# State products and scores on both halves of the array, first convolution tap on ScalarE

## What was changed

In the token stage the state's 64 rows are used twice: the first 256 columns of a group lie on partitions 0 to 63, the second 256 on 64 to 127 (`HALVES`). Every state product becomes two matmuls of 256 columns, one per half of the array, side by side in the order of issue. Scan, decay and the scaled copy cover 128 partitions by 256 columns. The weights `w_c` are loaded to both halves. One combining instruction reads two half banks, and a pair of output tiles is written only when the pair before is combined. The first tap and the bias of the convolution move to ScalarE (`taps`), with the tap weights of a layer copied to `tap_now`. In the first attention `score` issues two batches at once, alternating between the halves; `PE_ORDER` for heads of 64 loses the units `("s", 1)` and `("s", 3)`.

```diff
...
-        w_c = k.sb("w_c", [STATE, INNER])
+        w_c = k.sb("w_c", [P, INNER])
...
-        decay = k.sb("decay", [STATE, GT])
+        decay = k.sb("decay", [P, GT // 2])
...
-        bu = k.sb("bu", [STATE, GT])
-        state = k.sb("state", [STATE, GT])
+        tap_now = k.sb("tap_now", [P, 2, KI])
+        bu = k.sb("bu", [P, GT // 2])
+        state = k.sb("state", [P, GT // 2])
...
-        b_ps = c_ps[:, 0, :]
+        b_ps = c_ps[:, 0, 0:GT // 2]
...
+        HALVES = [(slice(0, STATE), slice(0, GT // 2)), (slice(STATE, P), slice(GT // 2, GT))]
...
-            sp.dma_start(w_c[:], io["w_c"][0]).then_inc(w_c_in, 16)
+            for rows, _ in HALVES:
+                sp.dma_start(w_c[rows, :], io["w_c"][0]).then_inc(w_c_in, 16)
...
-            sp.dma_start(decay[:], io["decay"]).then_inc(consts_in, 16)
+            for rows, cols in HALVES:
+                sp.dma_start(decay[rows, :], io["decay"][:, cols]).then_inc(consts_in, 16)
...
-                sp.wait_ge(bu_full, l * GROUPS)
+                sp.wait_ge(bu_full, l * GROUPS * 2)
...
-                sp.wait_ge(c_full, l * GROUPS * KI)
-                sp.dma_start(w_c[:], io["w_c"][at(l)].rearrange("l p n -> (l p) n")).then_inc(w_c_in, 16)
+                sp.wait_ge(c_full, l * GROUPS * KI * 2)
+                for rows, _ in HALVES:
+                    sp.dma_start(w_c[rows, :], io["w_c"][at(l)].rearrange("l p n -> (l p) n")).then_inc(w_c_in, 16)
...
             def step(l, g):
                 new, mid, fin = unit(l, g, 0), unit(l, g, 1), unit(l, g, 2)
 
+                def taps(m):
+                    n, lay, grp = new
+                    if m == 0 and grp == 0:
+                        if isinstance(n, int):
+                            act.wait_ge(consts_in, 16 * CONSTS)
+                        act.drain()
+                        act.activation(tap_now[:, 0, :].unsqueeze(1), conv_w[:, at(lay), :, TAPS - 1], ACT.Copy)
+                        act.activation(tap_now[:, 1, :].unsqueeze(1), conv_b[:, at(lay), :], ACT.Copy)
+                        act.drain()
+                    if m == 0:
+                        after(act, d_full, (n - 2) * 2 + 2)
+                    after(act, xp_full, n * 2 * KI + 2 * m + 1)
+                    act.activation(u[:, grp % 2, m, :], xp_ps[:, m % 2, :], ACT.Identity, scale=tap_now[:, 0, m:m + 1],
+                                   bias=tap_now[:, 1, m:m + 1]).then_inc(tap_done, 1)
+
                 def gates(m):
                     if new:
                         n, lay, grp = new
+                        taps(m)
                         if m == 0:
                             after(act, y_ready, (n - 2) * KI + KI)
                         after(act, xp_full, n * 2 * KI + 2 * m + 2)
...
-                    after(act, bu_full, mid[0] + 1)
+                    after(act, bu_full, (mid[0] + 1) * 2)
...
-                    act.activation(bu[:], b_ps[0:STATE, :], ACT.Copy, scale=INP).then_inc(bu_ready, 1)
+                    act.activation(bu[:], b_ps, ACT.Copy, scale=INP).then_inc(bu_ready, 1)
...
 
                 dve.drain()
                 n, lay, grp = new
-                if m == 0:
-                    after(dve, d_full, (n - 2) * 2 + 2)
-                after(dve, xp_full, n * 2 * KI + 2 * m + 1)
+                after(dve, tap_done, n * KI + m + 1)
                 acc = u[:, grp % 2, m, :].rearrange("p (s t) -> p s t", s=TPG)
                 xin = xp_ps[:, m % 2, :].rearrange("p (s t) -> p s t", s=TPG)
                 w = lambda tap: conv_w[:, at(lay), m, tap]
-                dve.tensor_scalar(u[:, grp % 2, m, :], xp_ps[:, m % 2, :], w(TAPS - 1), conv_b[:, at(lay), m],
-                                  ALU.mult, ALU.add)
                 for back in range(1, TAPS):
-                    dve.drain()
+                    if back > 1:
+                        dve.drain()
                     last = dve.scalar_tensor_tensor(acc[:, :, back:], xin[:, :, :TOK - back], w(TAPS - 1 - back),
                                                     acc[:, :, back:], ALU.mult, ALU.add)
                 last.then_inc(conv_done, 1)
...
                 for c in range(KI):
                     dve.drain()
                     after(dve, u_ready, n * KI + KI)
-                    after(dve, c_full, n * KI + c + 1)
-                    dve.scalar_tensor_tensor(u[:, grp % 2, c, :], u[:, grp % 2, c, :], d_vec[:, at(lay), c],
-                                             c_ps[:, c % 2, :], ALU.mult, ALU.add).then_inc(comb_done, 1)
+                    after(dve, c_full, (n * KI + (c | 1) + 1) * 2)
+                    halves = u[:, grp % 2, c, :].rearrange("p (h t) -> p h t", h=2)
+                    dve.scalar_tensor_tensor(halves, halves, d_vec[:, at(lay), c],
+                                             c_ps[:, :, HALVES[c % 2][1]], ALU.mult, ALU.add).then_inc(comb_done, 1)
 
             def step(l, g):
                 new, mid, fin = unit(l, g, 0), unit(l, g, 1), unit(l, g, 2)
...
 
             def mix(mid, cs):
                 n, lay, grp = mid
-                after(pe, w_c_in, (lay + 1) * 16)
+                after(pe, w_c_in, (lay + 1) * 32)
+                after(pe, comb_done, n * KI + cs[0])
                 for c in cs:
-                    after(pe, comb_done, n * KI + c - 1)
-                    pe.matmul(c_ps[:, c % 2, :], w_c[:, c * P:(c + 1) * P], state[:], start=True,
-                              stop=True).then_inc(c_full, 1)
+                    for h, (rows, _) in enumerate(HALVES):
+                        pe.matmul(c_ps[:, h, HALVES[c % 2][1]], w_c[rows, c * P:(c + 1) * P], state[rows, :], start=True,
+                                  stop=True).then_inc(c_full, 1)
 
             def step(l, g):
                 new, mid, fin = unit(l, g, 0), unit(l, g, 1), unit(l, g, 2)
...
-                    after(pe, comb_done, (n - 1) * KI + 3)
+                    after(pe, comb_done, n * KI)
...
-                        last = pe.matmul(b_ps[0:STATE, :], w_b[:, c, :], u[:, grp % 2, c, :],
-                                         start=(c == 0), stop=(c == KI - 1))
-                    last.then_inc(bu_full, 1)
+                        for rows, cols in HALVES:
+                            last = pe.matmul(b_ps[rows, :], w_b[:, c, :], u[:, grp % 2, c, cols],
+                                             start=(c == 0), stop=(c == KI - 1))
+                            if c == KI - 1:
+                                last.then_inc(bu_full, 1)
...
     if hd == 64:
         PE_ORDER = [("qk", 0), ("probs", 0), ("q", 0), ("qk", 1), ("probs", 1), ("q", 1), ("av", 0), ("qk", 2),
                     ("probs", 2), ("q", 2), ("av", 1), ("qk", 3), ("probs", 3), ("q", 3), ("av", 2), ("s", 0),
-                    ("q", 4), ("av", 3), ("s", 1), ("q", 5), ("out", 0), ("s", 2), ("out", 1), ("norm", 0),
-                    ("s", 3), ("proj", 0)]
+                    ("q", 4), ("av", 3), ("q", 5), ("out", 0), ("s", 2), ("out", 1), ("norm", 0), ("proj", 0)]
         ACT_ORDER = [("qk", 0), ("probs", 0), ("qk", 1), ("probs", 1), ("qk", 2), ("probs", 2), ("qk", 3),
                      ("probs", 3), ("v", 0), ("exp", 0), ("v", 1), ("out", 0), ("exp", 1), ("out", 1), ("norm", 0),
                      ("exp", 2), ("exp", 3)]
...
                 turn(s, j, "qk", i, [flat[:, (4 * i + n) * P:(4 * i + n + 1) * P] for n in range(4)])
 
             def score(t, s, j, b):
+
+
                 after(pe, tr_taken, ring_count(TR, s, "qk", 2 * nch // 4 - 1))
-                after(pe, s_taken, t * nb + b - 1)
-                masked = mask_dram is not None
-                if masked:
-                    pe.matmul(s_ps[:, b % 2, :], ident_b[:], mask_b[:].rearrange("p h t -> p (h t)"),
-                              start=True, stop=False)
-                for n, h in enumerate(heads_of(b)):
-                    r = (h % hpc) * pad
-                    last = pe.matmul(s_ps[:, b % 2, n * TOK:(n + 1) * TOK], qkT[r:r + hd, 0, h // hpc, :],
-                                     qkT[r:r + hd, 1, h // hpc, :], start=not masked, stop=not masked or n == hb - 1)
-                last.then_inc(s_full, 1)
+                after(pe, s_taken, t * nb + b)
+                for n in range(hb):
+                    for c in (b, b + 1):
+                        h = heads_of(c)[n]
+                        r = (h % hpc) * pad
+                        last = pe.matmul(s_ps[:, c % 2, n * TOK:(n + 1) * TOK], qkT[r:r + hd, 0, h // hpc, :],
+                                         qkT[r:r + hd, 1, h // hpc, :], start=True, stop=True)
+                        if n == hb - 1:
+                            last.then_inc(s_full, 1)
 
             def turn_probs(t, s, j, b):
                 after(pe, p_ready, t * nb + b + 1)
```

(5 more changed lines are left out.)

## The computation

```python
def _layer(x, W_in_l, cw, cb, WB, WC, Dv, Wo, g, b):      # token stage, 4 layers
    x_in, x_gate = jnp.split(x @ W_in_l.T, 2, axis=-1)    # 256 -> 2 x 512
    u = _silu(causal_depthwise_conv(x_in, cw, taps=4) + cb)
    Bu = u @ WB.T                                         # 512 -> 64
    hs = scan(h = 0.95 * h + 0.05 * Bu)                   # along the tokens
    y = (hs @ WC.T + Dv * u) * _silu(x_gate)              # 64 -> 512
    z = y @ Wo.T + x
    return (z - mean(z)) * rsqrt(var(z) + 1e-05) * g + b

# first attention: q, k, v = norm(x) @ w_qkv with rope;
# softmax(q @ k.T * 64 ** -0.5) @ v for each head, then @ w_out + b_out, plus x
```

## The kernel as it stood

| | |
|---|---|
| median of 3 runs | 2221.59 us (2219.05 to 4806.46) |
| the profiled execution's time, its span | 2220.25 us, 2218.4 us |
| busy over the span | TensorE 87%, weight loads 72%, VectorE 64%, ScalarE 43%, GpSimd 32% |
| 200 to 310 us (token stage), 110 us | TensorE 105.76, VectorE 88.14, ScalarE 33.41, GpSimd 48.65; granted clock 0.97 |
| 620 to 680 us (first attention), 60 us | TensorE 58.67, VectorE 33.97, ScalarE 22.10, GpSimd 14.20; granted clock 1.00 |
| first taps, line 309, VectorE | 64 of 810 ns |
| other taps, line 313, VectorE | 192 of 743 ns |
| state to output, line 414, TensorE | 128 of 622 ns |
| input to state, line 430, TensorE | 128 of 598 ns |
| scores of the first attention, line 887 | 512, first at 540.4 us, last at 908.6 us |

### Profiler output for the unedited kernel

How to read it: one execution, slowest core, us unless ns; L and a number is a source line. 1 busy time by engine, 2 the same in 40 slices (tenths; PEclk the granted TensorE clock), 3 DMA queues, 4 the chain that set the end, 5 groups by cost and what they waited for, 6 DMA issues and landing times. The chain is left out here.

```text
span 2218.4 us, 37583 instructions
## 1 busy us (share of the span) xinstructions
PE 1920.1 (87%) x13066; PEld 1605.1 (72%) x13082; DVE 1428.1 (64%) x2697; ACT 945.1 (43%) x1670; POOL 707.9 (32%) x554
## 2 busy tenths in 40 slices
PE   5999999976999999788848999999588864969995
PEld 3666666645888888677736999999466654969995
DVE  5888787865655565468864444554677757448883
ACT  2233333323333333356632444444255531348873
POOL 3253535336222222100033111310111102737775
PEclk9999999997999999989976999999699976979998
DMA  6010000000000000100010000000590000336665
GB/s 230 0 34 1 33 1 12 3 0 4 1 1 1 0 0 1 48 1 2 2 30 20 20 20 20 19 1 1 214 328 3 1 4 33 139 95 114 119 116 89
DMA packets 53474, 97.66 MB, mean 44 GB/s; under 512 B 9736, under 2 KB 40336, under 8 KB 51792
## 3 DMA queue, kind: packets, MB, share of 16 engines
q1 hardware_dynamic: 35296, 70.17, 9.9%
q0 software_dynamic: 18016, 25.47, 6.1%
HBM read 72.25 MB, written 41.22 MB: 51 GB/s over the span
## 5 line engine op out<-in xcount | busy, mean ns | idle before, releaser
L1671 DVE TENSOR_TENSOR m_h_lo<-m_h,m_h_hi 128x512 fp32r<-128x512 f32 x128 | 111.8, 885 | 100.8 <-ACT m_h_hi L1592 100.6
L1591 ACT ACTIVATE m_h<-m_up_ps,m_b_use 128x512 f32<-128x512 f32 x128 | 88.4, 691 | 197.3 <-PE m_up_ps L1810 183.5
L205 POOL TENSOR_TENSOR u<-u,gate 128x512 f32<-128x512 f32 x64 | 80.8, 1290 | 245.6 <-DVE u L324 245.6
L2363 PE MATMUL m_up_ps<-m_x_hi,m_up_hi 128*128 128x256 f32 x504 | 149.3, 296 | 11.4 <-DVE m_x_lo L2142 11.4
L313 DVE SCALAR_TENSOR_TENSOR u<-xp_ps,conv_w,u 128x508 f32<-128x508 f32 (+2 forms) x192 | 142.6, 743 | 17.9 <-issue 6.1
L1810 PE MATMUL m_dn_ps<-m_dn_hi,m_h_hi 128*128 128x256 f32 x512 | 145.8, 285 | 0.8 <-DVE mixed L1781 0.8
L1810 PE MATMUL m_dn_ps<-m_dn_hi,m_h_lo 128*128 128x256 f32 x512 | 145.6, 284 | 0.0
L2363 PE MATMUL m_up_ps<-m_x_lo,m_up_hi 128*128 128x256 f32 x504 | 144.6, 287 | 0.0
L2363 PE MATMUL m_up_ps<-m_x_hi,m_up_lo 128*128 128x256 f32 x504 | 144.5, 287 | 0.0
L1810 PE MATMUL m_dn_ps<-m_dn_lo,m_h_hi 128*128 128x256 f32 x512 | 144.5, 282 | 0.0
L656 POOL TENSOR_TENSOR a_qk<-a_qk,a_turned 128x512 f32<-128x512 f32 x64 | 82.7, 1292 | 162.7 <-DVE a_turned L733 162.4
(11 more groups left out here) (367 smaller groups left out, 5856.3 us busy)
## 6 DMA issues: line engine op xcount, KB each, us to landing
sorted<-in_empty SPq DMA_DIRECT2D x47, 273.0 KB, 14.3
m_xs<-sorted SPq DMA_DIRECT2D x47, 273.0 KB, 3.3
all_up<-in_m_up SPq DMA_DIRECT2D x16, 512.0 KB, 11.3
w_in<-in_w_in SPq DMA_DIRECT2D x4, 1024.0 KB, 6.5
w_up<-in_m_up SPq DMA_DIRECT2D x8, 512.0 KB, 3.6
w_dn<-in_m_dn SPq DMA_DIRECT2D x8, 512.0 KB, 4.1
all_dn<-in_m_dn SPq DMA_DIRECT2D x16, 256.0 KB, 11.8
a_w_qkv<-in_a_w_qkv SPq DMA_DIRECT2D x1, 3072.0 KB, 13.6
```

The costliest lines, as they stand in the source:

```text
L205: pool.tensor_tensor(u[:, grp % 2, c, :], u[:, grp % 2, c, :], gate[:, grp % 2, c, :], ALU.mult).then_inc(y_ready, 1)
L1591: act.activation(h[:, f, :], up_ps[:, f, :], ACT.Relu, bias=b_use[:, par, f:f + 1])
L1671: dve.tensor_tensor(h_lo[:, g % 2, f, :], h[:, f, :], h_hi[:, g % 2, f, :].bitcast(F32), ALU.subtract).then_inc(h_ready, 1)
L2363: last = pe.matmul(to, still(c, a), moving(c, b), start=(c == 0 and a + b == 0), stop=(c == n - 1 and a == 1))
```

## Forecast, written ahead of the run

The prediction took TensorE to bound both changed stages: 40 us off the token steps and 22 us off the attention, 2221.6 - 62 = 2160 us, later stages unchanged; range 2132 to 2190 us in 8 of 10 cases.

## On the chip

Change in run time: -3.1%.

The changed kernel takes 2153.11 us (median of 4 runs, 2146.75 to 2157.10) against 2221.02 us before: a ratio of 0.969, 95% interval 0.966 to 0.973. The time lies inside the predicted range, 7 us under the predicted value. One of the four executions of the kernel before took 4806.46 us; without it that kernel's median is 2220.45 us. The profiled execution took 2151.77 us, its span is 2150.0 us.

The account below looks back on a forecast made before the run.

Parts of the forecast that it names:

- matmuls on the two halves overlap: Pairs expected to overlap, since 32 16-row scores take 1.10 us and 8 64-row scores in one half 1.16 us.
- TensorE sets the pace of the token stage: TensorE, busy 96% of 200 to 310 us, sets the pace; VectorE is busy 80%, the rest mostly short issue gaps.
- doesn't become the limit: Token step: VectorE loses four first taps of 0.81 us and half a scan, about 4 us with gaps, so isn't limiting.
- The net of the token step: 3.5 us off TensorE, less about 1 us of new waiting: 2.5 us a step, times 16: 40 us.
- The new waits: Token step: second output pair waits for combining of the first, projection out for GpSimd's gating; about 1 us together.
- The attention: First attention's score pairs: 2.3 us off TensorE per tile, less 0.9 us waits; net 1.4 us, times 16: 22 us.
- the two waits named: Attention tile: pair 2, 3 waits for VectorE, and ScalarE's copy before the projection out is uncovered; 0.9 us for these.
- ScalarE takes the taps: Token stage: ScalarE, 30% busy, takes the first convolution taps from VectorE, four of 0.81 us a step.
- The rival, that pairs do not overlap,: Halves only double matmuls and loads, waits of 1 us a step, 0.9 a tile stay: about 2250 us; slower given 0.04.

## Review

### Why the predicted time held, and what was wrong behind it

**The main cause.** The token stage gained 52 us of the 68 because two engines were relieved at once: TensorE by the halved state products, VectorE by the first convolution tap that moved to ScalarE. Steady token step and busy time in it, means of two neighbouring steps, and the whole token stage (start to its last reciprocal):

| state products | first tap on | step | TensorE busy | VectorE busy | stage |
|---|---|---|---|---|---|
| full width | VectorE (before) | 27.8 us | 27.2 us | 23.7 us | 495.5 us |
| halves | VectorE | 28.1 us | 24.1 us | 23.0 us | 495.6 us |
| full width | ScalarE | 26.9 us | 26.9 us | 20.4 us | 473.5 us |
| halves | ScalarE (the change) | 24.6 us | 23.6 us | 19.8 us | 443.6 us |

With the halves but the tap left on VectorE the step did not get shorter (that kernel took 2208.8 us, and its gain lies in the attention, whose score pairs it keeps); with the tap alone moved it gained 0.9 us (2195.9 us in all); with both, 3.1 us. The changed kernel without the moved tap is 56 us slower than with it.

**That matmuls on the two halves overlap: right.** The prediction took it from 16-row scores later in the kernel, which run four side by side (the 32 and 8 that it counts are records, two to a matmul, which leaves the comparison as it is). The input product (`u` to the state) went from 3.58 to 1.88 us, a pair of output products (state to output) from 1.91 to 1.07, 3.4 us a step for the 3.5 forecast. The Trainium skill, "TensorE: Matmul & The Clock Gate", section "Packing small matmuls — row/col tiling", says that matmuls at different positions of the array run concurrently; the trace agrees, with 1.88 us for what took 3.58.

**That TensorE sets the pace of the token stage: this step failed.** The prediction read it from busy shares, 96% against VectorE's 80%, and named the short gaps between VectorE's instructions without adding them up. In the step from 200.04 us VectorE had 23.8 us of work, 3.0 us of such gaps (0.07 to 0.25 us each, ahead of 26 of its instructions) and 1.0 us of waiting for output products, which made up the whole 27.8 us; TensorE's work alone needs 26.9 us (measured with only the tap moved, where TensorE is busy all the time). So each engine held up the other. Halving the products took 3 us off TensorE but left VectorE's work and gaps at 26.7 to 26.9 us, and with the 1.3 us that VectorE then waited for the new output pair the step was 28.0 to 28.2 us. The prediction booked the whole gain on TensorE, and the moved tap only as "doesn't become the limit": on that account the halves without the tap should have gained about the whole 40 us, and they gained nothing. TensorE at 96% was no proof either: between 90 and 400 us its weight loads for the output products waited 11 times for VectorE's combining, 7.6 us in total, partly under matmuls whose modelled ends still counted as busy.

**The net of the token step: 2.5 us forecast, 3.1 measured.** The forecast was 3.5 us off TensorE and 1 us of new waiting. The new waits on TensorE are there as named (0.3 us for the combining, 0.7 to 0.8 us for the gating) and sum to the 1 us forecast. TensorE's busy time fell from 26.9 us (with only the tap moved) to 23.6, by 3.3. The 0.9 us that VectorE had cost before, which the prediction didn't see, come on top: 3.3 + 0.9 - 1.0 is about the 3.1 measured. Sixteen steady steps give 50 of the stage's 52 us.

**The attention: 22 us forecast, 12 measured**, against a kernel that has the change but the scores in single batches as before (2163.0 us, 10 more than the changed kernel, as 2 us went in later stages that are the same in both). The mechanism was right: a pair of batches takes the time of one (1.09 us), and the two waits named are there. The terms that were mis-sized: the saving was 2.2 us for the 2.3 booked and the waits 1.05 for 0.9, so 1.09 us a tile instead of 1.4; and the forecast multiplied by 16, while only eleven distances between the bias additions of the sixteen tiles are steady ones. The time to the first addition and the twelfth distance gained 2.4 us together, but the thirteenth, with no new tile behind it, grew by 2.3, from 16.8 to 19.1 us: its second pair waited 2.5 us for VectorE and then took 1.92 us instead of 1.09, at a granted clock of 0.56 (838 to 841 us).

**That the total came out 7 us from the forecast is luck.** The token stage gave 12 us more than forecast (52 for 40) and the score pairs 10 less (12 for 22). The rest of the 68 us, 2.9 in two long attention tiles of the kernel before (26.4 and 26.1 us) and 1.6 in the later stages, is none of the change's.

**ScalarE takes the taps: right.** ScalarE is busy 12.0 of 24.7 us. The Trainium skill, "ScalarE: Activation LUTs", section "Table sets: the hidden batching unit", says that cheap functions such as identity are in every set; the trace agrees: the stage's two sources of table loads (ahead of the gate and of the square root) have 15 each, as before.

**The rival, that pairs do not overlap,** did not come about. Issuing all of one half ahead of the other, which undoes part of the overlap, cost 27 us (2180.2 us): the input product took 2.79 us instead of 1.88, the score pair 1.64 instead of 1.09.

### What to carry to other kernels

Add the gaps between an engine's instructions, and its waits, to its busy time before calling another engine the limit: here VectorE at 80% busy had no free time. If two engines are within 1 us of each other in a step, relieving one alone may bring no more than what lies between them (here 0.9 us for VectorE and nothing for TensorE), so price the two reliefs together (here 3.1 us). When a unit of work that covered another engine's latency is merged into a neighbour, book the uncovered wait (here 1.05 us a tile of 2.2 saved) and count only the steady tiles.

### What the runs showed of the hardware

- Matmuls on opposite halves overlap even when they are not issued alternately. Four records on one half of the rows followed by four on the other (the output product) take 1.07 us, the same as alternating, and two of the eight start within the first 0.05 us. Eight and eight take 2.79 us against 1.88 alternating and 3.58 at full width on halves of the columns (the input product), and 1.64 against 1.09 us on halves of the rows (the scores); in both, two records start side by side from the fifth on. All three fit a reach of four records ahead; no run varied it. The Trainium skill, "TensorE: Matmul & The Clock Gate", section "Packing small matmuls — row/col tiling", under what overlaps and what doesn't, says that matmuls start and end in program order. With starts in order, the output product's second half could not begin before the first one's fourth record, 0.64 us in (3 x 0.213), and would end at 1.49 us; 1.07 us were measured from the first start to the next full-width one, so for matmuls on different halves the measurement speaks against it.
- A stretch of half-array matmuls took about 0.2 us beyond its records: 1.91 us for four of 0.427 us (512 columns), 1.07 us for eight of 0.213 us (256 columns), two at a time.
- An activation from PSUM with scale and bias read from memory took 774 ns for 128x512, the copies and gates from PSUM of the same size, without such operands, 592 to 597 ns; the same tap on VectorE took 810 ns.
